# Eight cores, a gated two-layer block: where the sums over the SSM states are transposed, and where the gate z is

## The chip, the cores and the metric

The kernel runs on the 8 cores of one Trainium2 chip. Each core works alone on one batch row's half of the tokens (4 batches of 512 tokens, 256 tokens per core) and writes 256 x 512 outputs; nothing is exchanged. The metric is the device time in microseconds of the slowest core. Engines in the text: PE is TensorE, DVE VectorE, ACT ScalarE, POOL GpSimd, SP the engine that issues most DMAs.

## The reference, cut to what matters

```python
x = x + tanh(g_xattn[0]) * ssm(ctx, z=layernorm(x), ...)        # L0 xattn
x = x + tanh(g_ffn[0]) * ternary_hadamard_ffn(layernorm(x), ...)  # L0 ffn
x = x + tanh(g_xattn[1]) * rope_attention(layernorm(x), ctx, ...) # L1 xattn
x = x + tanh(g_ffn[1]) * ternary_linear(layernorm(x), ...)        # L1 ffn

# ssm: e = 512 channels, n = 16 states, t = 512 tokens
u = silu(conv(in_proj(ctx)));  B, C, dt = x_proj(u)
delta = softplus(dt_proj(dt) + b)
state[e, n] = state[e, n] * exp(delta * A[e, n]) + delta * u * B[n]   # over t
y[e, t] = sum_n state[e, n] * C[n, t]
y = (y + D[e] * u[e, t]) * silu(z[e, t])
return y transposed to [t, e]
```

The reference passes layernorm(x) as z, and the layernorm of one token stands in z as one row along t (x is 512 x 512, so the row index of z is a channel e). The kernel's z is x_all[:, own tokens], normalised with the mean and variance of its partition.

## The kernel before, in words

Channels lie on the 128 partitions in ET = 4 tiles, tokens along the free axis. The SSM is a loop of NSTEP = 64 steps k = 4 n + e (state n, channel tile e), written out by hand on every engine with semaphores between them; nothing but the written order and the waits sets the order of the work. For each step:

- ACT writes the decays exp(delta * A) (L828) into one of three PSUM banks, at most three steps ahead of the scan.
- DVE (L1085, `drive`), or POOL (L1396) for the states in POOL_STATES, multiplies B by delta * u; DVE then runs the recurrence over 512 tokens in one instruction (L1105).
- POOL multiplies the state by C over the core's own 256 tokens (L1388) into one of NPROD = 6 buffers `prod`; DVE does the last two steps (L1112).
- PE replicates row n of B and of C over the partitions (L431); ACT copies C out (L802, `copy_c`). PE also sums the products over n in PSUM (`sum_states`, L446): an identity matmul over a pair of steps, 512 f32 columns, which leaves y with channels on partitions in banks 0 and 1. In PE's order `sum_states(n - 1)` stands between the replication of B(n + 1) and that of C(n + 1).
- Between its exponentials ACT also takes the sums and the roundings of the ternary weights (L734, L739), and DVE cuts them (L1061, L1067): `act_work` and `dve_work` list them by step.

After the last step: ACT has taken SiLU of the normalised z (L836); DVE multiplies y by it, four 128 x 256 pieces (L1118); PE transposes the pieces (L494), eight of 128 x 128, into banks 2 and 3; DVE adds tanh(g) times that to x (L1124) with tokens on partitions, and takes the layernorm's moments (L975, L981). The value projection of the later attention (`project`, L392, four token tiles of two f32 matmuls, each of which the profile shows as two passes of 512 columns) is put around this: tiles 0 and 1 before `sum_states(15)`, tiles 2 and 3 after the transposes. Then PE runs 16 warming matmuls (`keep_warm`, L388), a small transpose of scales (L511), the transposes of the quantised rows (L517), and the hidden groups of the ternary FFN (L527): 16 groups of 16 bf16 matmuls, gate and up in turn. ACT copies the projected values out (L844) and normalises x for the FFN (L840).

## Time and profile before

| | us |
|---|---|
| median of three timed runs (lowest to highest) | 342.88 (342.59 to 346.38) |
| the profiled execution's own time | 343.43 |
| span of its slowest core, core 6 | 341.6 |
| spans of core 5, and of the other six | 341.4, and 337.3 to 338.8 |
| time outside that span | 1.8 |
| scan and products on core 6, first to last product | 47.8 to 171.3 |
| first hidden group of the FFN on core 6 | 185.1 |

The profile is of core 6 unless another is named; its times count from the span's start. Engines are asynchronous, so a share of busy time is an average over stages; for each stage the wait that ends last is what counts. PEclk is the clock that TensorE was granted, 1.00 for 2.4 GHz and 0.50 for 1.2 GHz, as a mean over the stretch.

### The profile page before, as it was taken

The page shows a single profiled execution, that of the slowest core. Times are in us where ns is not written, and L with a number is a line of the kernel's source. Part 1 is how long each engine was busy: PE and PEld are TensorE (multiplying, and loading weights), DVE is VectorE, ACT ScalarE, POOL GpSimd, SP SyncE. Part 2 cuts the span into 40 slices and gives each one's busy share as a digit, 9 for nine tenths or more (in the row PEclk, how much of TensorE's full clock was granted, in tenths as well). Part 3 has the DMA queues.
Part 4 walks back from the last instruction along what each step waited for, and adds up shares of the span by engine and source line. Part 5 has one row for each costly group of instructions (what it writes and reads, how often), then busy time and mean ns, then how long its engine had stood idle before and what let it go on. Part 6 is the DMA issues. An engine that isn't in the chain of part 4 may idle for free.

```text
span 341.6 us, 3876 instructions; the slowest of 8 cores (337.3 to 341.6 us)
## 1 busy us (share of the span) xinstructions
PE 255.0 (75%) x1252; PEld 119.6 (35%) x1252; DVE 272.6 (80%) x410; ACT 196.3 (57%) x268; POOL 160.8 (47%) x176
## 2 busy tenths in 40 slices
PE   5988406574647537657797993778987999999995
PEld 2433301120212211222245973753431344445541
DVE  0697799998998999968969799983369888874675
ACT  1766979696874967857933310064351367766411
POOL 0016533999898998999410679300041111111010
PEclk9898755555765855555888997699997699999999
DMA  6999910051670020000004550094312220000001
GB/s 185 312 274 342 283 52 2 12 235 25 220 236 11 0 88 35 1 0 1 0 4 165 95 88 0 5 224 81 123 32 48 53 52 6 3 1 13 5 2 61
DMA packets 12984, 28.83 MB, mean 84 GB/s; under 512 B 2818, under 2 KB 3778, under 8 KB 11842
## 3 DMA queue, kind: packets, MB, share of 16 engines
q1 hardware_dynamic: 12388, 28.48, 29.3%
q8 instruction: 10, 0.16, 0.2%
q0 software_dynamic: 576, 0.10, 0.2%
q14 instruction: 10, 0.08, 0.1%
HBM read 23.16 MB, written 0.52 MB: 69 GB/s over the span
## 4 chain that ended last, share of the span: by engine, by line
PE 33%; DVE 22%; POOL 16%; issue 11%; ACT 10%; DMA 5%; SPq 1%; POOLq 0%; DVEq 0%
POOL shared L1388 7%; PE ps L639 5%; PE ps L673 5%; DMA work<-in_gate 5%; PE ps L619 4%; DVE work L1105 4%; PE ps L527 4%; POOL down L1396 3%; PE ps L446 3%; POOL work L1396 2%; DVE work L1273 2%; PE ps L565 2%; ACT ps L828 2%; PE ps L388 2%; PE ps L425 2%
## 5 line engine op out<-in xcount | busy, mean ns | idle before, releaser
L446 PE MATMUL ps<-shared,ident_ones 128*128 128x512 f32 x64 | 60.8, 1059 | 38.3 <-POOL shared L1388 33.8
L1388 POOL TENSOR_TENSOR shared<-work 128x256 f32<-128x256 f32 x62 | 53.3, 865 | 16.5 <-DVE work L1105 16.3
L1273 DVE TENSOR_REDUCE work<-ps 128x1 f32<-128x512 f32 x64 | 41.7, 685 | 10.2 <-PE ps L619 9.8
L1105 DVE TENSOR_TENSOR_SCAN work<-ps,work 128x512 f32<-128x512 f32 x36 | 43.1, 1209 | 3.4 <-POOL shared L1388 1.9
L828 ACT ACTIVATE ps<-work,packed 128x512 f32<-128x512 f32 x60 | 39.8, 682 | 7.5 <-DVE work L1105 7.3
L923 ACT ACTIVATE work<-ps 128x1024 f32<-128x1024 f32 x32 | 32.7, 1022 | 19.0 <-PE ps L673 18.6
L446 PEld LDWEIGHTS ps<-shared,ident_ones 128*128 128x128 f32 x64 | 15.9, 299 | 67.0 <-POOL shared L1388 58.4
L1452 POOL DMA_DIRECT2D work<-work x16 | 8.1, 508 | 46.1 <-ACT work L908 40.8
L619 PE MATMUL ps<-work 96*128 96x512 bf16 x64 | 27.0, 428 | 2.9 <-DVE work L1273 2.7
L431 PE MATMUL ps<-work,rows_values 96*128 96x512 bf16 (+1 forms) x32 | 13.2, 469 | 20.5 <-DVE work L1085 10.9
L739 ACT ACTIVATE work<-work,packed,wrec 128x2048 f32<-128x2048 f32 x13 | 27.0, 2088 | 2.5 <-DVE wrec L1056 2.5
L388 PE MATMUL ps<-gate 128*128 128x512 bf16 x104 | 25.1, 394 | 2.9 <-ACT work L872 1.7
L1347 POOL TENSOR_SCALAR small<-small 128x1 f32<-128x1 f32 (+1 forms) x7 | 1.3, 190 | 48.7 <-DVE small L981 48.6
L673 PE MATMUL ps<-work 98*128 98x256 bf16 x128 | 24.2, 281 | 0.0
L639 PE MATMUL ps<-work,rows_values 128*32 128x256 f32 x256 | 20.5, 391 | 0.1
L1085 DVE TENSOR_TENSOR work<-ps,work 128x512 f32<-128x512 f32 x28 | 18.7, 670 | 0.7 <-POOL work L1379 0.7
L1357 POOL TENSOR_TENSOR work<-work 128x512 f32<-128x512 f32 x4 | 5.1, 1270 | 28.9 <-DVE work L1003 28.9
L547 PE MATMUL ps<-had,work 128*128 128x128 f32 x64 | 11.5, 363 | 7.9 <-DVE work L1201 7.9
L1105 DVE TENSOR_TENSOR_SCAN work<-ps,down 128x512 f32<-128x512 f32 x12 | 14.4, 1211 | 3.8 <-POOL shared L1388 3.7
L840 ACT ACTIVATE work<-work,small 128x512 f32<-128x512 f32 x6 | 4.9, 813 | 20.6 <-DVE small L986 20.6
L431 PEld LDWEIGHTS ps<-work,rows_values 96*128 96x128 bf16 x32 | 4.3, 140 | 35.3 <-DVE work L1085 14.5
L673 PEld LDWEIGHTS ps<-work 98*128 98x128 bf16 x128 | 10.4, 100 | 16.7 <-issue 12.6
(209 smaller groups left out, 561.4 us busy)
## 6 DMA issues: line engine op xcount, KB each, us to landing
work<-in_gate SPq DMA_DIRECT2D x2, 2048.0 KB, 21.5
work<-in_up SPq DMA_DIRECT2D x2, 2048.0 KB, 20.1
work<-in_down SPq DMA_DIRECT2D x2, 2048.0 KB, 9.5
work<-work SPq DMA_DIRECT2D x48, 64.0 KB, 2.6
work<-work SPq DMA_DIRECT2D x46, 32.0 KB, 2.0
work<-in_ctx_kv SPq DMA_DIRECT2D x2, 512.0 KB, 6.2
work<-in_x_all SPq DMA_DIRECT2D x1, 1024.0 KB, 21.7
work<-in_w_q SPq DMA_DIRECT2D x1, 1024.0 KB, 6.1
```

The costliest lines, as they stand in the source:

```text
L388: mm(ps[:, bank, :], gate16[:, 0, 0:P], gate16[:, 0, 0:512], start=True, stop=True)
L446: mm(ps[:, e // 2, :], ident, pair, start=n == 0, stop=n == DS - 1).then_inc(ysum, 1)
L619: mm(ps[:, n_max % 2, :], qT[0:KROWS, h, t * P:(t + 1) * P], kT[0:KROWS, h, :], start=True, stop=True).then_inc(st_max, 1)
L639: last = mm(ps[row:row + 32, 6, 0:SQ], vx[:, kt, at:at + 32], pt[:, unit % 4, j, :], start=kt == 0, stop=kt == UNITS - 1)
L673: last = mm(ps[:, slot + j // 2, (j % 2) * SQ:(j % 2 + 1) * SQ], kT[0:KROWS + 2, QUAD * q + j, v * P:(v + 1) * P], qT[0:KROWS + 2, QUAD * ...
L739: f(raw_chunk(w, c), raw_chunk(w, c), ACT.Identity, bias=magic, scale=wrec[:, w:w + 1]).then_inc(w_rounded, 1)
L828: f(decay(k), delta[:, e, :], ACT.Exp, scale=a_neg[:, e, n:n + 1]).then_inc(da_ready, 1)
L923: f(pt[:, unit % 4].rearrange("p j c -> p (j c)"), ps[:, 2 + 2 * (unit % 2):4 + 2 * (unit % 2), :].rearrange("p a c -> p (a c)"), ACT.Exp, ...
L1085: tt(dbu[:, i % 3, :], ps[:, 4 + n % 2, :], du[:, e, :], ALU.mult).then_inc(dbu_done, 1)
L1105: v.tensor_tensor_scan(hs[:, k % 3, :], decay(k), step_input, 0.0, ALU.mult, ALU.add).then_inc(scan_done, 1)
L1273: v.tensor_reduce(mx[:, t, h:h + 1], ps[:, n_max % 2, :], AX.X, ALU.max).then_inc(max_done, 1)
L1388: g.tensor_tensor(prod[:, k % NPROD, :], hs[:, k % 3, S - SQ:S], crep[:, n % 2, :], ALU.mult).then_inc(prod_done, 1)
```

## The change

The products are now summed with tokens on partitions. For every step PE issues two f32 transposes (one per 128 tokens) that accumulate into banks 0 and 1, after both banks are opened by two bf16 matmuls of zeros; the skip term D * u goes in by matmuls with u as the stationary operand. `ysum` and the waits for it count steps and no longer pairs. z is normalised by ACT in the loop (four Identity activations, at steps 55, 56, 57 and 59), transposed by PE into banks 4 and 7 ahead of `sum_states(15)`, and SiLU reads PSUM. DVE's four multiplications become two 128 x 512 ones, which also take tanh(g), and the addition to x is an instruction of its own. All four value tiles are projected after `sum_states(15)`.

```diff
-VALUE_BANKS = (7, 4, 5, 6)
+VALUE_BANKS = (5, 2, 3, 6)
+Z_BANKS = (4, 7)
...
+        spread_work(act_work, "z", None, (55, 56, 57, 59))
...
             def sum_states(n):
                 if n == 0:
                     pe.wait_ge(k_rest, 4)
-                for e in range(0, ET, 2):
+                    for t in range(TQ):
+                        mm(ps[:, t, :].rearrange("p (a c) -> p a c", a=ET), zero16[:], zero16[:].unsqueeze(1).broadcast_to([P, ET, P]), start=True, stop=False)
+                for e in range(ET):
                     k = n * ET + e
-                    for skipped in (e, e + 1):
-                        if n == SKIP_AT[skipped]:
-                            mm(y_sum(skipped), skip_diag[:, skipped, :], u[:, skipped, S - SQ:S], start=False, stop=False)
-                    if k + 1 < NSTEP - LAST:
-                        pe.wait_ge(prod_done, k + 2)
+                    if n == SKIP_AT[e]:
+                        for t in range(TQ):
+                            own = slice(S - SQ + t * P, S - SQ + (t + 1) * P)
+                            mm(ps[:, t, e * P:(e + 1) * P], u[:, e, own], skip_diag[:, e, :], start=False, stop=False)
+                    if k < NSTEP - LAST:
+                        pe.wait_ge(prod_done, k + 1)
                     else:
-                        pe.wait_ge(prod_last, k + 2 - (NSTEP - LAST))
-                    pair = prod[:, k % NPROD:k % NPROD + 2, :].rearrange("p i c -> p (i c)")
-                    mm(ps[:, e // 2, :], ident, pair, start=n == 0, stop=n == DS - 1).then_inc(ysum, 1)
+                        pe.wait_ge(prod_last, k + 1 - (NSTEP - LAST))
+                    for t in range(TQ):
+                        last = mm(ps[:, t, e * P:(e + 1) * P], prod[:, k % NPROD, t * P:(t + 1) * P], ident, is_transpose=True, start=False, stop=k == NSTEP - 1)
+                    last.then_inc(ysum, 1)
...
+            pe.wait_ge(zn_ready, ET)
+            pe.wait_ge(ccopy, DS)
+            for t in range(TQ):
+                for e in range(ET):
+                    last = tr(ps[:, Z_BANKS[t], e * P:(e + 1) * P], sz[:, e, t * P:(t + 1) * P], ident)
+                last.then_inc(zT_ready, 1)
+            sum_states(DS - 1)
             pe.wait_ge(values_loaded, 32)
-            pe.wait_ge(ccopy, DS)
-            project(VALUE_BANKS[0], ctxT, w_v, 2, 0, vproj)
-            project(VALUE_BANKS[1], ctxT, w_v, 2, 1, vproj)
-            sum_states(DS - 1)
-            for e in range(ET):
-                pe.wait_ge(yg_ready, e + 1)
-                for t in range(TQ):
-                    last = tr(ps[:, 2 + t, e * P:(e + 1) * P], yg[:, e, t * P:(t + 1) * P], ident)
-                    if e == ET - 1:
-                        last.then_inc(ytp_ready, 1)
-
             await_b_used(DS - 1)
-            for t in range(2, T):
+            pe.wait_ge(scan_done, NSTEP)
+            for t in range(T):
                 project(VALUE_BANKS[t], ctxT, w_v, 2, t, vproj)
 
             pe.wait_ge(x_ssm, TQ)
-            keep_warm(3, 16)
+            pe.wait_ge(szT_ready, TQ)
+            keep_warm(7, 16)
...
+            def normalise_z(e):
+                act.wait_ge(z_loaded, 16)
+                act.wait_ge(ln_shift, 1)
+                f(sz[:, e, :], sz[:, e, :], ACT.Identity, bias=nmr[0][:, e:e + 1], scale=rstd[0][:, e:e + 1]).then_inc(zn_ready, 1)
...
-            act.wait_ge(z_loaded, 16)
-            act.wait_ge(ln_shift, 1)
-            for e in range(ET):
-                f(sz[:, e, :], sz[:, e, :], ACT.Silu, bias=nmr[0][:, e:e + 1], scale=rstd[0][:, e:e + 1]).then_inc(gate_z, 1)
+            act.wait_ge(zT_ready, TQ)
+            for t in range(TQ):
+                f(szT[:, t, :], ps[:, Z_BANKS[t], :], ACT.Silu).then_inc(szT_ready, 1)
...
-            for e in range(ET):
-                dve.wait_ge(gate_z, e + 1)
-                dve.wait_ge(ysum, (NSTEP - ET + e) // 2 + 1)
-                tt(yg[:, e, :], y_sum(e), sz[:, e, :], ALU.mult).then_inc(yg_ready, 1)
...
+            dve.wait_ge(ysum, NSTEP)
+            for t in range(TQ):
+                dve.wait_ge(szT_ready, t + 1)
+                ins = stt(szT[:, t, :], ps[:, t, :], tg[:, 0:1], szT[:, t, :], ALU.mult, ALU.mult)
+            link(ins)
             dve.wait_ge(x_loaded, 16)
             for t in range(TQ):
-                dve.wait_ge(ytp_ready, t + 1)
-                link(stt(x[:, t, :], ps[:, 2 + t, :], tg[:, 0:1], x[:, t, :], ALU.mult, ALU.add))
+                link(tt(x[:, t, :], szT[:, t, :], x[:, t, :], ALU.add))
                 moments(x, t)
...
-                    pool.wait_ge(ysum, (k - NPROD) // 2 + 1)
+                    pool.wait_ge(ysum, k - NPROD + 1)
```

On PE, from the last states of the scan to the FFN, this stood in the row before (rows_values is the selector that replicates B and C; `shared` holds the products):

```order
L446 MATMUL ps<-shared,ident_ones 128x512 x2
L431 MATMUL ps<-work,rows_values 128x256
L446 MATMUL ps<-shared,ident_ones 128x512 x2
L392 MATMUL ps<-work 128x512 x4
L446 MATMUL ps<-shared,ident_ones 128x512 x2
L494 MATMUL ps<-ident_ones,work 128x128 x8
L392 MATMUL ps<-work 128x512 x4
L388 MATMUL ps<-gate16 128x512 x16
L511 MATMUL ps<-ident_ones,work 128x128 x2
```

And on PE at the same place now (the line numbers are those of the changed file):

```order
L449 MATMUL ps<-ident_ones,shared 128x128 x8
L431 MATMUL ps<-work,rows_values 128x256
L449 MATMUL ps<-ident_ones,shared 128x128 x8
L494 MATMUL ps<-ident_ones,sz 128x128 x8
L449 MATMUL ps<-ident_ones,shared 128x128 x8
L392 MATMUL ps<-work 128x512 x8
L388 MATMUL ps<-gate16 128x512 x16
L512 MATMUL ps<-ident_ones,work 128x128 x2
```

The eight transposes moved from behind the last sum (of y) to ahead of it (of z), and the first four value matmuls from ahead of the last sum to behind it. On ACT, from step 55 to the end of the loop, this stood before (L828 exponentials, L802 copy of C, L739 rounding, L836 SiLU of z, L844 values):

```order
L828 ACTIVATE ps<-work,packed 128x512
L802 ACTIVATE work<-ps 128x256
L828 ACTIVATE ps<-work,packed 128x512 x3
L739 ACTIVATE work<-work,packed,wrec 128x2048
L828 ACTIVATE ps<-work,packed 128x512
L802 ACTIVATE work<-ps 128x256
L828 ACTIVATE ps<-work,packed 128x512 x2
L739 ACTIVATE work<-work,packed,wrec 128x2048
L828 ACTIVATE ps<-work,packed 128x512 x2
L836 ACT_TABLE_LOAD
L836 ACTIVATE sz<-sz,small 128x256 x4
```

And on ACT now, from step 55 to step 59:

```order
L834 ACTIVATE ps<-work,packed 128x512
L802 ACTIVATE sz<-sz,small 128x256
L808 ACTIVATE work<-ps 128x256
L834 ACTIVATE ps<-work,packed 128x512
L802 ACTIVATE sz<-sz,small 128x256
L834 ACTIVATE ps<-work,packed 128x512
L802 ACTIVATE sz<-sz,small 128x256
L834 ACTIVATE ps<-work,packed 128x512
L740 ACTIVATE work<-work,packed,wrec 128x2048
L834 ACTIVATE ps<-work,packed 128x512
L802 ACTIVATE sz<-sz,small 128x256
```

Four activations on z (L802 of the changed file) came in between the exponentials. On DVE, behind the last products (L1112), this stood before:

```order
L1112 TENSOR_TENSOR shared<-work 128x256 x2
L1113 TENSOR_SCALAR small<-wscale,tg 128x1
L1114 TENSOR_SCALAR small<-wscale 128x1
L1118 TENSOR_TENSOR work<-ps,sz 128x256 x4
L1124 SCALAR_TENSOR_TENSOR work<-ps,tg,work 128x512
L975 BN_STATS small<-work 128x6
```

And on DVE now:

```order
L1118 TENSOR_TENSOR shared<-work 128x256 x2
L1119 TENSOR_SCALAR small<-wscale,tg 128x1
L1120 TENSOR_SCALAR small<-wscale 128x1
L1126 SCALAR_TENSOR_TENSOR sz<-ps,tg,sz 128x512 x2
L1130 TENSOR_TENSOR work<-sz,work 128x512
L981 BN_STATS small<-work 128x6
```

The two gating instructions read the sums directly, and no PE work stands between them and the addition.

## Rows read from the trace of the kernel before

**Rows 1.** The chain that ended last, shares of the span by line.

```profile
by line: issue 11.1%; POOL shared L1388 7.0%; PE ps L639 5.4%; PE ps L673 5.2%; DMA work<-in_gate 5.2%; PE ps L619 4.3%; DVE work L1105 4.2%; PE ps L527 3.6%; POOL down L1396 3.4%; PE ps L446 2.6%; POOL work L1396 2.1%; DVE work L1273 2.1%;
```

**Rows 2.** Busy us of each engine in a stretch of the scan, then PEclk, DMA.

```profile
60.00:75.00 15.00, 10.48 (x15) 3.35 (x15) 14.34 (x19) 11.81 (x14) 15.00 (x17) 0.50 0.38 140
```

**Rows 3.** Waits from 47 to 171: who for whom, us in total, times, longest.

```profile
POOL shared L1388 <- DVE work L1105: 16.3, 12, 2.6
...
ACT work L802 <- PE ps L431: 12.4, 6, 3.8
...
DVE work L1105 <- POOL shared L1388: 7.2, 11, 0.8
...
DVE work L1105 <- ACT ps L828: 1.4, 3, 0.6
```

**Rows 4.** Timeline behind the last step: start us, us, engine, line, shapes, count.

```profile
170.55 0.75 DVE L1112 TENSOR_TENSOR shared<-work 128x256 f32<-128x256 f32 x2
...
171.36 2.08 PE L446 MATMUL ps<-shared,ident_ones 128*128 128x512 f32 x2 [2.83 <-DVE shared L1112]
...
173.23 1.67 PE L494 MATMUL ps<-ident_ones,work 128*128 128x128 f32 x8
...
173.54 0.75 DVE L1118 TENSOR_TENSOR work<-ps,sz 128x256 f32<-128x256 f32 x2 [1.39 <-PE ps L446]
...
174.90 0.75 DVE L1124 SCALAR_TENSOR_TENSOR work<-ps,tg,work 128x512 f32<-128x512 f32 x1 [0.61 <-PE ps L494]
...
178.00 0.18 DVE L981 BATCH_NORM_AGGREGATE small<-small 128x2 f32<-128x6 f32 x1
```

**Rows 5.** Timeline of PE from the value projection to the FFN.

```profile
174.73 3.60 PE L392 MATMUL ps<-work 128*128 128x512 f32 x8
...
178.17 3.62 PE L388 MATMUL ps<-gate 128*128 128x512 bf16 x16
...
182.87 0.68 PE L511 MATMUL ps<-ident_ones,work 128*128 128x128 f32 x4 [1.08 <-issue]
...
183.92 0.38 PE L517 MATMUL ps<-ident,work 128*128 128x128 bf16 x4 [0.37 <-DVE work L990]
...
185.08 1.91 PE L527 MATMUL ps<-work,gate 128*128 128x128 bf16 x16
...
186.78 1.72 PE L527 MATMUL ps<-work,up 128*128 128x128 bf16 x16
...
188.34 1.06 PE L527 MATMUL ps<-work,gate 128*128 128x128 bf16 x16
```

**Rows 6.** Stretches of 2 us behind the scan, columns as in rows 2.

```profile
172.00:174.00 2.00, 2.00 (x6) 0.89 (x4) 0.61 (x3) 1.08 (x3) 0.00 (x0) 0.50 0.00 0
174.00:176.00 2.00, 2.00 (x9) 1.25 (x8) 1.36 (x3) 0.00 (x0) 0.00 (x0) 0.87 0.04 8
...
186.00:188.00 2.00, 2.00 (x22) 2.00 (x20) 1.86 (x3) 0.07 (x1) 0.00 (x0) 0.50 0.29 55
```

**Rows 7.** Sixteen f32 transposes of the keys, and the clock in their second half.

```profile
36.95 2.63 PE L400 MATMUL ps<-ident_ones,work 128*128 128x128 f32 x16
...
38.00:40.00 2.00, 2.00 (x9) 1.31 (x7) 1.30 (x3) 2.00 (x4) 1.82 (x3) 0.50 0.89 280
```

**Rows 8.** Timeline of ACT near the end of the loop.

```profile
155.62 2.10 ACT L739 ACTIVATE work<-work,packed,wrec 128x2048 f32<-128x2048 f32 x1 [0.83 <-DVE wrec L1056]
...
166.08 2.08 ACT L836 ACTIVATE sz<-sz,small 128x256 f32<-128x256 f32 x4
```

**Rows 9.** PE on core 7: last y sum, values, warming matmuls, first hidden group.

```profile
168.63 2.08 PE L446 MATMUL ps<-shared,ident_ones 128*128 128x512 f32 x2 [3.23 <-DVE shared L1112]
...
172.21 4.67 PE L392 MATMUL ps<-work 128*128 128x512 f32 x8
...
176.72 3.62 PE L388 MATMUL ps<-gate 128*128 128x512 bf16 x16
...
182.49 1.05 PE L527 MATMUL ps<-work,gate 128*128 128x128 bf16 x16
```

More of the change, by code:

```diff
@@ L94, in gated_layers @@
         sz = sb("sz", [P, ET, SQ])
+        zero16 = sb("zero16", [P, P], BF16)
         gate16 = sb("gate16", [P, 4, DFF], BF16)
@@ L146, in gated_layers @@
         dbu, hs, crep, prod = f32(46, 3, S), f32(52, 3, S), f32(58, 2, SQ), f32(0, NPROD, SQ, of=shared)
-        yg = f32(46, ET, SQ)
+        szT = sz[:].rearrange("p e c -> p (e c)").rearrange("p (t c) -> p t c", t=TQ)
         fin_place = fin16[:].rearrange("p k n -> p (k n)").bitcast(F32)
@@ L274, in gated_layers @@
             bn_done ln_stats ln_var ln_rstd ln_shift v_step a_step
-            inproj conv0 conv_done u_ready gate_z xdbl_ready bc_hi bc_r1 bc_mid bc_mid2 bc_lo dtlo_ready
+            inproj conv0 conv_done u_ready xdbl_ready bc_hi bc_r1 bc_mid bc_mid2 bc_lo dtlo_ready
             dt_ps sp_abs sp_relu sp_ready delta_ready du_ready before_ready masked warm_ready
-            brep_ready crep_ready ccopy da_ready dbu_done pool_dbu_done bcopy scan_done prod_done prod_last ysum yg_ready ytp_ready x_ssm
+            brep_ready crep_ready ccopy da_ready dbu_done pool_dbu_done bcopy scan_done prod_done prod_last ysum zn_ready zT_ready szT_ready x_ssm
             xn_ready xq_ready xqT_ps xqT_ready adq_ready sbc_ready srep_ps srep_ready gate_ps up_ps gate_scaled silu_done
@@ L287, in gated_layers @@
          bn_done, ln_stats, ln_var, ln_rstd, ln_shift, v_step, a_step,
-         inproj, conv0, conv_done, u_ready, gate_z, xdbl_ready, bc_hi, bc_r1, bc_mid, bc_mid2, bc_lo, dtlo_ready,
+         inproj, conv0, conv_done, u_ready, xdbl_ready, bc_hi, bc_r1, bc_mid, bc_mid2, bc_lo, dtlo_ready,
          dt_ps, sp_abs, sp_relu, sp_ready, delta_ready, du_ready, before_ready, masked, warm_ready,
-         brep_ready, crep_ready, ccopy, da_ready, dbu_done, pool_dbu_done, bcopy, scan_done, prod_done, prod_last, ysum, yg_ready, ytp_ready, x_ssm,
+         brep_ready, crep_ready, ccopy, da_ready, dbu_done, pool_dbu_done, bcopy, scan_done, prod_done, prod_last, ysum, zn_ready, zT_ready, szT_ready, x_ssm,
          xn_ready, xq_ready, xqT_ps, xqT_ready, adq_ready, sbc_ready, srep_ps, srep_ready, gate_ps, up_ps, gate_scaled, silu_done,
@@ L810, in copy_b @@
                 f(brep[i % 2], ps[:, 4 + n % 2, :], ACT.Copy).then_inc(bcopy, 1)
-            weight_work = {"sum": sum_chunk, "round": round_chunk,
+            weight_work = {"sum": sum_chunk, "round": round_chunk, "z": lambda _, e: normalise_z(e),
                            "hi": lambda _, i: split_hi(k_parts, i, k_moved, 0, k_hi),
@@ L951, in _ @@
             v.memset(gate16[:, 0, 0:512], 0.0).then_inc(warm_ready, 1)
+            v.memset(zero16[:], 0.0).then_inc(warm_ready, 1)
             dve.wait_ge(packed_loaded, 16)
@@ L1110, in _ @@
                 dve.wait_ge(ccopy, DS)
-                dve.wait_ge(ysum, (k - NPROD) // 2 + 1)
+                dve.wait_ge(ysum, k - NPROD + 1)
                 tt(prod[:, k % NPROD, :], hs[:, k % 3, S - SQ:S], crep[:, (DS - 1) % 2, :], ALU.mult).then_inc(prod_last, 1)
```

3 lines of the change are left out of this document (removed).

## The prediction, made before the changed kernel ran

> **What bounds the kernel now.** I read the chain of work that ended last first. It is spread thin: the largest single line is POOL's product by C with 7.0%, the sums on PE have 2.6%, that is 8.9 us of 341.6 [rows 1]. So a stage has to be asked what waits in it, and there are two that the change touches.
>
> The scan: in a typical stretch POOL is busy 15.00 of 15 us and DVE 14.34, while PE has 10.48 at half clock [rows 2]. The list of waits says the same: DVE and POOL wait for each other (POOL 16.3 us for the scan, DVE 7.2 for POOL), and neither has a row in which it waits for PE's sums. PE is felt only round a corner: ACT waits 12.4 us for the replicated C, which stands behind the sums in PE's queue, and of that 1.4 us arrive at DVE, as late decays [rows 3].
>
> The end of the scan: here everything is in one line. The last products start at 170.55, the last pair sum takes PE 2.08 us, DVE idles 1.39 before its second two multiplications, PE's eight transposes take 1.67, and only at 174.90 does x get its first tile; the second tile's moments end at 178.18 [rows 4]. PE meanwhile projects values (eight passes, 174.73 to 178.17), warms (16 matmuls), waits 1.08 for the scales and 0.37 for quantised rows, and begins the FFN's hidden groups at 185.08 [rows 5]. In that stage the clock matters as much as the waits: it is 0.50 in 172 to 174, rises at about 174.5 (0.87 over the next stretch: 0.52 us at half), and is down again in 186 to 188 [rows 6], so that the first two hidden groups last 1.91 and 1.72 us where the third lasts 1.06, as does the first on core 7 (1.05) [rows 5, 9].
>
> **The change part by part.** The sum is made against the profiled execution, 343.43; the median of the runs lies 0.55 below it, and I take that off at the end.
>
> *Sums in the scan.* Per state, four f32 passes (two pairs of 2.08, 4.2 us) become eight transposes, about 0.21 each by the eight of y [rows 4], 1.7 us, on an engine that neither DVE nor POOL waits for. POOL's finer wait for free product buffers is worth nothing, since it had no wait there. What can come back is the C row: it stands behind two transposes instead of a 2.08 us pair sum, over 1 us earlier per state. That removes at most the 1.4 us of DVE behind ACT; where POOL is full it buys nothing. A loss is hardly possible: the matmuls of zeros run once, ahead of the first product's sum, in PE's idle time. I take -0.5, with ends 0 and -1.4.
>
> *z in the loop.* Four activations on 128 x 256 with the operands of the present SiLU, 0.52 each (2.08 for four, [rows 8]), 2.1 us in all. The exponentials of the next steps queue behind them. The cover is ACT's waiting: behind the exponential of step 58 it idles 0.83 for the scale of the third weight [rows 8], and the other two sit where it waits for C [rows 3]. ACT runs up to three steps ahead, so about 1 us of delay at steps 56 to 58 does not reach the scan. If that cover were gone the price would be 1 us; I take 0. The eight transposes of z run before the last sum, when PE is idle; SiLU from PSUM, two of 128 x 512, replaces four of half the size, and is followed by the same 4 us of rounding, so 0.
>
> *The tail on DVE.* After the last product (171.30) PE owes two transposes: 0.4 us by the rate of rows 4, at most 0.9 with load and drain, so the sums stand at 172.2. DVE then runs two multiplications of 0.75, and per tile an addition (at most the same 0.75) with its moments. One tile costs 1.6 now too (from 174.90 to the second's end at 178.18 are two), so the second tile's moments end at 172.2 + 1.5 + 3.3 = 177.0, where they ended at 178.18: 1.2 us earlier [rows 4].
>
> *PE's queue behind the scan.* That gain is not delivered, because PE now has the longer line. All 16 value passes lie behind the last sum, where eight did, and the warming, the scales, the quantised rows and the hidden groups are queued behind them. At full clock a pass costs 0.43 (174.73 to 178.17 for eight), at half clock 0.86. The stretch begins at half clock. Its rise came 3.2 us after the last sum's start on core 6 (171.36 to 174.5). On core 7 the eight passes took 4.67 against 3.60, which is 2.5 passes at the half clock, 2.1 us into a projection that began 3.6 us after the sum: 5.7 us [rows 5, 6, 9]. I take 4.0, nearer to core 6, as nothing waits inside the new stretch. So: 16 x 0.43 = 6.9, plus half of 4.0, is 8.9, ending at 181.1; 16 warming matmuls 3.5 make 184.6. From the scales' matmul to the first hidden group are 185.08 - 182.87 = 2.21 less the 0.37 of waiting for DVE, 1.84 [rows 5]: the hidden groups begin at 186.4, 1.4 us later than now (1.0 and 2.2 for the two ends).
>
> *The clock of the hidden groups.* On core 6 the FFN began 3.3 us after the last warming matmul's end (181.79 to 185.08) and ran its first two groups at half clock; on core 7 it was 2.2 us (180.34 to 182.49) and the first group took the full-clock 1.05 [rows 5, 9]. In the changed kernel the scales, the quantised rows and the hidden groups follow the warming at once, 1.84 us. I therefore expect the full clock there, and the slowest core gets back 1.91 + 1.72 - 2 x 1.06 = 1.5 us.
>
> Transposes and the clock: sixteen f32 transposes back to back begin at 36.95, and in 38 to 40, with PE busy all 2.00 us, the clock is 0.50 [rows 7]. So transposes do not keep the clock up here, and a loop and a tail of transposes leave the value passes to start at 1.2 GHz. The Trainium skill says the same of them (TensorE: Matmul & The Clock Gate, Part 4: PE-mode transpose): transpose mode does not count as activity as matmuls do, so the full clock does not engage for it. This speaks against the change; the trace agrees in that one stretch, with 0.50. By the rule the sum stands as it is; if transposes did count, it would be the third case below.
>
> Sum: scan -0.5, hidden groups 1.4 later, clock -1.5: -0.6 (from -1.9 to +0.7). 343.43 - 0.6 = 342.8, and less 0.55 a median of **342.3**.
>
> **The rivals.**
> 1. *The queue without the give-back, slower.* The 1.4 us stay and the clock is not regained, because it falls all the same, or because the core that ends last is one that never lost it. -0.5 + 1.4 = +0.9, and with the late rise +1.7: 343.8 to 344.6. For it: core 7 has no clock to regain. Against: core 6 ends last, 2.8 us behind all cores but core 5, and it has lost it. The PEclk of the first two hidden groups decides: at 0.50 this case holds.
> 2. *PE's sums did bind the scan.* 8.9 us of the chain less the 2.08 of the tail are 6.8; a pair sum of 2.08 becomes 0.9, which returns 3.9: with -0.1 for the rest, 338.9. Against it stand the waits, which know no row of DVE or POOL for PE.
> 3. *The clock is full when the values begin.* Then 6.9 + 3.5 + 1.84 end at 184.4, 0.6 earlier than now, and DVE, 1.2 us earlier, allows it: -0.5 - 0.6 - 1.5 = -2.6, 340.3. Rows 7 speak against it.
> 4. *The clock never rises in that stretch.* Value passes 13.8 and warming 7 us: +8 to +9, 351. No core shows so long a stretch at half clock there.
>
> **How the numbers follow.** Forecast 0.52; rival 1 0.22; rival 2 0.08; rival 3 0.10; rival 4 0.03; anything else 0.05. The forecast's own range is 341.0 to 343.6; with rivals 1 and 3 it becomes 340.0 to 345.0, which leaves out rivals 2, 4 and the rest. A change of 2% is 6.9 us, about what a measurement of this kernel can tell from no change; only rival 4 and parts of the rest reach it: faster 0.03, within 0.93, slower 0.04.
>
> **What would show it.** In the new profile: from the last product to the second tile's moments 6.5 us instead of 7.6; a projection of 16 passes of 8.5 to 9.7 us, begun at PEclk 0.50; no idle PE between the warming and the scales; the first two hidden groups of 1.06 each, begun about 15.9 us after the last products, where it was 14.5; the scan from first product to last within 1.4 us of 123.5. I would be wrong if the scan moved by more, if DVE and not PE came last ahead of the hidden groups, or if a later stage took up or doubled the difference.

## The result, and the profile of the changed kernel

The changed kernel takes 345.34 us (median of 12 runs, 343.33 to 351.96) where the kernel before, run beside it, takes 342.88 us (median of 12, 340.99 to 346.38). The ratio is 1.0058, 95% interval 1.0032 to 1.0083: 2.0 us slower by this ratio (the medians lie 2.5 us apart), inside the 2% that count as no change, but on the other side of the forecast of 342.3 and just above the range's end of 345.0. Ratios are taken from the runs in the chip's fast state alone, without slower ones such as that of 351.96 us. The profiled execution took 344.52 us, with a span of 342.7 on core 3.

The chain of waits has the new lines. The values' projection (L392) now stands in it with 5% and the warming matmuls (L388) with 4%, neither of which was among the lines of [rows 1]; 9.2 and 3.5 us of these lie in one piece behind the scan. Of the sums only the last four transposes are left in it, 1.1 us:

```profile
POOL shared L1394 6%; PE ps L640 5%; DVE work L1111 5%; PE ps L674 5%; PE ps L392 5%; PE ps L620 4%; PE ps L388 4%; POOL down L1402 3%; PE ps L528 3%; PE ps L409 3%; POOL work L1402 2%; DVE work L1279 2%; DMA shared<-in_w_in 2%; PE ps L566 2%; ACT work L740 2%
```

The end of the scan, core 3, to be held against [rows 4]. Columns: start, duration (us), engine, line, operation, count, and the idle time ahead with what ended it:

```profile
170.27 0.75 DVE L1118 TENSOR_TENSOR shared<-work 128x256 f32<-128x256 f32 x2
170.74 1.11 PE L449 MATMUL ps<-ident_ones,shared 128*128 128x128 f32 x4 [4.29 <-DVE shared L1118]
...
171.65 9.41 PE L392 MATMUL ps<-work 128*128 128x512 f32 x16
171.90 1.41 DVE L1126 SCALAR_TENSOR_TENSOR sz<-ps,tg,sz 128x512 f32<-128x512 f32 x2 [0.69 <-PE ps L449]
173.34 0.69 DVE L1130 TENSOR_TENSOR work<-sz,work 128x512 f32<-128x512 f32 x1
...
176.31 0.18 DVE L987 BATCH_NORM_AGGREGATE small<-small 128x2 f32<-128x6 f32 x1
```

From the last products to the second tile's moments it is 176.49 - 170.27 = 6.2 us (7.6 before, 6.5 forecast). PE runs 9.4 us of values over that, and the queue behind it goes on:

```profile
184.35 0.61 PE L512 MATMUL ps<-ident_ones,work 128*128 128x128 f32 x4
184.80 0.61 PE L518 MATMUL ps<-ident,work 128*128 128x128 bf16 x8
186.01 1.05 PE L528 MATMUL ps<-work,gate 128*128 128x128 bf16 x16 [0.61 <-ACT work L866]
186.91 1.06 PE L528 MATMUL ps<-work,up 128*128 128x128 bf16 x16
```

No idle time stands ahead of the scales (1.08 us in [rows 5]), the hidden groups begin 15.7 us after the last products, and both first groups have the full clock's 1.06 us. In stretches of 2 us (busy us of PE, PEld, DVE, ACT, POOL, then PEclk, DMA share and GB/s) the clock rises during 176 to 178 (0.89 is 0.44 of 2 us at half, so at 176.4, 4.8 us into the values; 4.0 forecast), and then something new is seen behind the second of the FFN's two Hadamard products (matmuls with a fixed matrix, L548):

```profile
174.00:176.00 2.00, 2.00 (x4) 0.76 (x3) 1.90 (x5) 0.60 (x1) 0.85 (x2) 0.50 0.00 0
176.00:178.00 2.00, 2.00 (x6) 0.93 (x5) 1.06 (x5) 0.33 (x1) 0.97 (x3) 0.89 0.00 0
186.00:188.00 2.00, 1.99 (x36) 2.00 (x37) 0.77 (x2) 0.45 (x2) 0.00 (x0) 1.00 0.60 119
222.00:224.00 2.00, 0.20 (x2) 0.01 (x1) 1.86 (x7) 0.83 (x1) 0.00 (x0) 1.00 0.39 135
224.00:226.00 2.00, 0.47 (x2) 0.20 (x3) 1.90 (x5) 1.47 (x2) 0.00 (x0) 0.56 1.05 406
226.00:228.00 2.00, 2.00 (x6) 0.69 (x5) 1.97 (x6) 1.56 (x2) 0.00 (x0) 0.50 1.10 158
```

PE is idle from 222.2 to 225.5 there, and the clock falls from 1.00 to 0.50. On the same core of the kernel before the clock did not fall there (the seven warming matmuls L388 take 1.69 us, those of the changed kernel 3.17): the Hadamard product itself ran partly at half clock, 5.47 us for 3.84, and left PE a gap of 1.70 us instead of 3.32:

```profile
215.04 5.47 PE L547 MATMUL ps<-had,work 128*128 128x128 f32 x32 [1.89 <-DVE work L1201]
222.22 1.69 PE L388 MATMUL ps<-gate 128*128 128x512 bf16 x7 [1.70 <-ACT work L872]
```

```profile
218.36 3.84 PE L548 MATMUL ps<-had,work 128*128 128x128 f32 x32 [2.54 <-DVE work L1207]
...
225.53 3.17 PE L388 MATMUL ps<-gate 128*128 128x512 bf16 x7 [3.32 <-ACT work L877]
```

The first fence is the kernel before, the second the changed one, both core 3.

A table by stage makes the sum. Each number is the mean over the eight cores of one profiled execution, from the starts of the first product by C, the last products, the first hidden group, the first Hadamard product, the first down projection, the first and the last score product of the maxima, and from the end of the span:

| kernel | scan | last products to hidden groups | hidden to Hadamard | Hadamard to down | down to scores | scores | rest | sum without the scan |
|---|---|---|---|---|---|---|---|---|
| before | 122.76 | 14.49 | 24.75 | 19.88 | 24.98 | 50.11 | 35.91 | 170.12 |
| after | 122.85 | 15.49 | 24.26 | 20.44 | 24.90 | 50.48 | 35.96 | 171.53 |
| difference | +0.09 | +1.00 | -0.49 | +0.56 | -0.08 | +0.37 | +0.05 | +1.41 |

+1.41 and +0.09 are 1.5 us of the 2.0 measured (its interval is 1.1 to 2.8). The time ahead of the first product is left out. By core it is 44.8 to 47.8 us before and 45.0 to 47.4 after, so that it has much to do with which core ends last: cores 5 and 6 of the kernel before begin their products 1.4 to 3.0 us later than the others. The stage "hidden to Hadamard" took 25.6 to 25.8 us on cores 0, 5 and 6 before and 24.2 on the others; after, 24.1 to 24.6 on all. The stage "Hadamard to down" took 19.8 on seven cores before and 20.3 on core 5; after, it takes 21.3 on cores 2, 3 and 7 and 20.3 on core 0, and just these four have the longest spans (341.2 to 342.7, the others 338.4 to 339.4).

### The profile page after: what moved, and what is told of

Its sections match the earlier page's. It is cut to its first block, busy times and chain, and to the rows that moved or that the text cites. A ratio compares the mean times of both kernels' runs of the same rounds, so it can differ in the third digit from the quotient of the medians.

```text
span 342.7 us, 4026 instructions; the slowest of 8 cores (338.4 to 342.7 us)
## 1 busy us (share of the span) xinstructions
PE 240.4 (70%) x1326; PEld 125.4 (37%) x1326; DVE 272.8 (80%) x409; ACT 197.7 (58%) x270; POOL 161.6 (47%) x176
## 4 chain that ended last, share of the span: by engine, by line
PE 40%; DVE 20%; POOL 14%; issue 12%; ACT 9%; DMA 2%; POOLq 0%; DVEq 0%; SPq 0%
POOL shared L1394 6%; PE ps L640 5%; DVE work L1111 5%; PE ps L674 5%; PE ps L392 5%; PE ps L620 4%; PE ps L388 4%; POOL down L1402 3%; PE ps L528 3%; PE ps L409 3%; POOL work L1402 2%; DVE work L1279 2%; DMA shared<-in_w_in 2%; PE ps L566 2%; ACT work L740 2%
## 5 line engine op out<-in xcount | busy, mean ns | idle before, releaser
L449 PE MATMUL ps<-ident_ones,shared 128*128 128x128 f32 x128 | 41.5, 441 | 48.9 <-POOL shared L1394 44.4
L1394 POOL TENSOR_TENSOR shared<-work 128x256 f32<-128x256 f32 x62 | 53.2, 863 | 16.5 <-DVE work L1111 16.3
L449 PEld LDWEIGHTS ps<-ident_ones,shared 128*128 128x128 f32 x128 | 20.6, 209 | 71.5 <-POOL shared L1394 63.8
L388 PE MATMUL ps<-gate 128*128 128x512 bf16 x104 | 27.5, 422 | 4.5 <-ACT work L877 3.3
L431 PE MATMUL ps<-work,rows_values 96*128 96x512 bf16 (+1 forms) x32 | 14.1, 500 | 23.3 <-DVE work L1091 13.9
L1353 POOL TENSOR_SCALAR small<-small 128x1 f32<-128x1 f32 (+1 forms) x7 | 2.0, 286 | 48.4 <-DVE small L987 48.4
L392 PE MATMUL ps<-work 128*128 128x512 f32 x32 | 17.7, 705 | 0.0
L388 PEld LDWEIGHTS ps<-gate 128*128 128x128 bf16 x104 | 10.7, 106 | 18.4 <-issue 5.0
L548 PE MATMUL ps<-had,work 128*128 128x128 f32 x64 | 9.5, 318 | 8.4 <-DVE work L1207 8.4
```

What stands on the lines that cost most here:

```text
L388: mm(ps[:, bank, :], gate16[:, 0, 0:P], gate16[:, 0, 0:512], start=True, stop=True)
L392: last = mm(ps[:, bank, :], lhs[:, k, t * P:(t + 1) * P], w[:, k, :], start=k == 0, stop=k == n - 1)
L449: last = mm(ps[:, t, e * P:(e + 1) * P], prod[:, k % NPROD, t * P:(t + 1) * P], ident, is_transpose=True, start=False, stop=k == NSTEP - 1)
L1394: g.tensor_tensor(prod[:, k % NPROD, :], hs[:, k % 3, S - SQ:S], crep[:, n % 2, :], ALU.mult).then_inc(prod_done, 1)
```

## The experiments

Three theories were stated. **Q**: PE's queue behind the scan, all values and the warming behind the last sum, costs the time. **S**: the transposing sums themselves cost it. **C**: the clock in the later stages decides, lost and regained by how long PE idles. The tables below have the same stages (the scan and the two that do not move left out). Each comparison of 5 rounds has its own runs of the kernel before beside it, with medians of 342.9 to 343.3 us.

| kernel | last products to hidden groups | hidden to Hadamard | Hadamard to down | scores | sum without the scan | ratio to before, 95% |
|---|---|---|---|---|---|---|
| before | 14.49 | 24.75 | 19.88 | 50.11 | 170.12 | |
| after | 15.49 | 24.26 | 20.44 | 50.48 | 171.53 | 1.0058 (1.0032 to 1.0083) |
| values early | 13.60 | 25.24 | 19.86 | 50.67 | 170.19 | 1.0008 (0.9976 to 1.0039) |
| before, values late | 17.27 | 24.38 | 20.01 | 50.41 | 172.91 | 1.0097 (1.0058 to 1.0135) |
| 8 warming matmuls | 13.71 | 24.15 | 20.00 | 50.12 | 168.82 | 0.9975 (0.9946 to 1.0004) |
| padded scan | 15.19 | 24.19 | 20.25 | 50.45 | 170.96 | one time, 342.96 us |
| values early, 24 warming | 13.54 | 24.21 | 20.01 | 50.70 | 169.31 | 0.9975 (0.9948 to 1.0002) |
| longer Hadamard | 15.39 | 24.17 | 19.80 | 50.96 | 171.18 | 1.0058 (1.0028 to 1.0087) |
| before, 20 warming | 14.44 | 24.14 | 19.90 | 50.09 | 169.40 | 0.9992 (0.9961 to 1.0022) |
| 8 warming, longer Hadamard | 13.78 | 24.28 | 20.26 | 50.74 | 169.94 | 1.0001 (0.9978 to 1.0024) |
| after, filled scores | 15.55 | 24.29 | 20.19 | 48.04 | 168.91 | 1.0006 (0.9989 to 1.0023) |
| before, filled scores | 14.04 | 24.77 | 20.01 | 47.81 | 167.84 | 0.9922 (0.9895 to 0.9950) |
| 8 warming, filled scores | 13.80 | 24.26 | 20.26 | 47.99 | 167.17 | 0.9952 (0.9917 to 0.9988) |
| values early, 24 warming, filled scores | 13.33 | 24.21 | 20.12 | 47.94 | 166.50 | 0.9908 (0.9882 to 0.9935) |

**Values early.** In the changed kernel, the first two value tiles are projected ahead of the last step's sums, while PE waits for the last products:

```diff
-VALUE_BANKS = (5, 2, 3, 6)
+VALUE_BANKS = (4, 7, 5, 6)
...
+            pe.wait_ge(values_loaded, 32)
+            pe.wait_ge(szT_ready, TQ)
+            for t in range(2):
+                project(VALUE_BANKS[t], ctxT, w_v, 2, t, vproj)
             sum_states(DS - 1)
...
-            for t in range(T):
+            for t in range(2, T):
                 project(VALUE_BANKS[t], ctxT, w_v, 2, t, vproj)
...
-            keep_warm(7, 16)
+            keep_warm(3, 16)
...
+            pe.wait_ge(vcopy, 2)
```

> The changed kernel, with value tiles 0 and 1 projected ahead of the last state's sums, as soon as SiLU has read the transposed z. Theory Q (PE's queue behind the scan is what the change costs): from the last products to the first hidden group 15.5 us (mean of the cores in the changed kernel) falls to 13.5 to 14.3, where DVE's line comes last; ratio to the kernel before 0.995 to 1.001. Rival S (the transposing sums themselves cost it) and rival C (only the clock of later stages costs it, the start of the hidden groups does not matter): ratio stays at 1.006 within 0.002, under S with that distance still at 15 or more.

The queue went from 15.49 to 13.60 us, as Q says. But the hidden groups lost the clock on six of eight cores (25.3 to 25.8 us). PE on core 3:

```profile
174.77 3.63 PE L388 MATMUL ps<-gate 128*128 128x512 bf16 x16 [0.38 <-DVEq L1135]
180.28 0.68 PE L515 MATMUL ps<-ident_ones,work 128*128 128x128 f32 x4 [1.88 <-issue]
...
182.51 1.91 PE L531 MATMUL ps<-work,gate 128*128 128x128 bf16 x16
184.21 1.66 PE L531 MATMUL ps<-work,up 128*128 128x128 bf16 x16
```

The warming now ends 1.88 us too early, and the first groups take 1.91 and 1.66 us, as in [rows 5]. So the shorter queue gained 1.9 us and the clock took back 1.0 in the next stage (24.26 to 25.24). This is C beside Q.

**Before, values late.** In the kernel before, only the order of the first two value tiles is changed: they go behind the eight transposes of y.

```diff
-            project(VALUE_BANKS[0], ctxT, w_v, 2, 0, vproj)
-            project(VALUE_BANKS[1], ctxT, w_v, 2, 1, vproj)
             sum_states(DS - 1)
...
-            for t in range(2, T):
+            for t in range(T):
                 project(VALUE_BANKS[t], ctxT, w_v, 2, t, vproj)
```

> The kernel before, with nothing changed but the place of value tiles 0 and 1: behind the transposes of y, with tiles 2 and 3. Theory Q: eight passes of 0.43 more in PE's line, 3.4 us, of which about 1.5 were waiting before: the hidden groups start 1.5 to 2.0 us later than 14.5 after the last products; ratio 1.003 to 1.007. Rival S: 1.000 within 0.002, since no sum is changed. Rival C: between, as the clock falls.

PE on core 0:

```profile
170.47 2.07 PE L446 MATMUL ps<-shared,ident_ones 128*128 128x512 f32 x2 [3.17 <-DVE shared L1110]
172.33 1.91 PE L492 MATMUL ps<-ident_ones,work 128*128 128x128 f32 x8
174.04 7.12 PE L392 MATMUL ps<-work 128*128 128x512 f32 x16
```

With the old sums and the old tail, the late values alone cost 2.8 us in the stage (more than the 1.5 to 2.0 expected) and 0.97% of the time. Part of the excess is a granted clock of 0.81 that most of its cores show in this stage; cores 0 and 1, which do not, take 16.5 and 17.2 us where they took 14.6 and 14.7. S is not needed for a loss of this kind.

**8 warming matmuls** in the changed kernel:

```diff
-            keep_warm(7, 16)
+            keep_warm(7, 8)
```

> The changed kernel with 8 warming matmuls instead of 16 behind the value projection. Theory Q: PE's line is 1.7 us shorter at full clock, the hidden groups start at 13.9 to 14.2 instead of 15.5, and the clock holds over the short gap: ratio 1.000 to 1.003. Rival S: 1.006. Rival C: the start comes forward but the first two hidden groups fall back to half clock on most cores (1.5 us), ratio 1.004 to 1.008.

PE on core 4:

```profile
171.04 9.23 PE L392 MATMUL ps<-work 128*128 128x512 f32 x16
180.11 1.89 PE L388 MATMUL ps<-gate 128*128 128x512 bf16 x8
181.83 0.61 PE L512 MATMUL ps<-ident_ones,work 128*128 128x128 f32 x4
...
183.49 1.05 PE L528 MATMUL ps<-work,gate 128*128 128x128 bf16 x16 [0.42 <-ACT work L866]
```

Eight matmuls of 0.22 us fewer shorten the stage by 1.8 us, one for one: even with half the warming PE's queue still comes last on six cores, and only on cores 0 and 1 does PE wait for DVE's quantised rows, 0.26 and 0.39 us. All cores keep the full clock in the hidden groups. The ratio falls from 1.0058 to 0.9975, that is 2.8 us. Of the 2.7 by which the stages without the scan became shorter, 1.8 are the queue; the others are clock falls behind it that came less often in this execution (0.4 behind the Hadamard product, 0.4 in the scores). Q is shown for its stage: the length of that queue sets when the hidden groups begin, and it can be cut.

**Padded scan.** In the changed kernel, two matmuls of zeros are added to the sums of each step in all states but the last two, so that PE has more to do in the scan than before (busy 78.1 us from 47 to 171 on core 3; 56.7 in the changed kernel, 72.1 in the kernel before):

```diff
+                    if n < DS - 2:
+                        for t in range(TQ):
+                            last = mm(ps[:, t, :].rearrange("p (a c) -> p a c", a=ET), zero16[:], zero16[:].unsqueeze(1).broadcast_to([P, ET, P]), start=False, stop=False)
                     last.then_inc(ysum, 1)
```

> The changed kernel with two added matmuls of zeros (128 x 512 bf16, which add nothing to the sums) behind each step's two transposes, in states 0 to 13: PE's work per state grows by 8 x 0.43, 3.4 us. Theory Q: PE does not bind the scan, first to last product stays at 122.9 within 0.3 us on every core. Rival S (PE's sums bind the scan, so that their price shows there): first to last product grows by 3 us or more.

The scan is 122.9 us on every core (122.8 without), so it does not feel PE. The same stretch of the scan on core 3, first the changed kernel, then the padded one (columns as above):

```profile
60.00:75.00 15.00, 8.06 (x27) 4.53 (x27) 14.34 (x18) 12.01 (x14) 15.00 (x17) 0.50 0.40 140
```

```profile
60.00:75.00 15.00, 9.16 (x40) 5.09 (x40) 14.34 (x17) 13.03 (x17) 15.00 (x16) 0.89 0.37 140
```

PE's work and its clock (0.50 and 0.89) differ; DVE's 14.34 and POOL's 15.00 do not, nor did they in [rows 2]. That speaks against S and against the second rival of the prediction.

**Values early, 24 warming matmuls.** The first experiment with its idle time filled:

```diff
-            keep_warm(3, 16)
+            keep_warm(3, 24)
```

> The kernel after, with the first two value tiles projected ahead of the last step's sums (as in the run with the values early) and 24 warming matmuls instead of 16 ahead of the scales. Theory C (the clock of the later stages decides what the queue saves): with values early and 16 warming matmuls PE idled 1.9 us ahead of the scales and six of eight cores ran the first hidden groups at half clock (25.3 to 25.8 us from the first hidden group to the first Hadamard); with the idle time filled this is 24.1 to 24.5 on all cores, last products to first hidden group stays at 13.4 to 13.9, and the ratio to before is 0.995 to 0.999. Theory Q alone (only the queue's length matters): the 24 cost nothing and gain nothing, ratio 1.000 to 1.002 as with 16.

```profile
176.72 5.35 PE L388 MATMUL ps<-gate 128*128 128x512 bf16 x24 [0.38 <-DVEq L1135]
182.22 0.68 PE L515 MATMUL ps<-ident_ones,work 128*128 128x128 f32 x4 [0.15 <-issue]
...
184.44 1.05 PE L531 MATMUL ps<-work,gate 128*128 128x128 bf16 x16
185.33 1.06 PE L531 MATMUL ps<-work,up 128*128 128x128 bf16 x16
```

On core 3 the gap ahead of the scales is 0.15 us, and the first groups take 1.05 and 1.06; the stage is 24.2 on all eight cores, the queue no longer (13.54). The eight matmuls cost nothing and returned 1.0 us, as C expected. The ratio went from 1.0008 to 0.9975, with intervals that overlap.

**Before, 20 warming matmuls.** The same in the kernel before (`keep_warm(3, 20)` for 16):

> The kernel before with 20 warming matmuls instead of 16 ahead of the scales. Theory C: cores 0, 5 and 6, which idled about 1.1 us there and lost the clock, go from 25.7 us to 24.2 from the first hidden group to the first Hadamard; the other cores pay 0.5 to 0.9 us in the queue. The mean of the eight falls by 0 to 0.3 us, ratio 0.998 to 1.002. If the slow first groups of these cores have nothing to do with the idle time, they stay at 25.7 and the ratio is 1.001 to 1.003.

All eight cores now take 24.1 to 24.2 us from hidden groups to Hadamard; the queue did not grow in the mean (14.44). So the slow groups of the kernel before were the gap ahead of the scales, and they could be had back without the change. The time, 0.9992 (0.9961 to 1.0022), does not tell this from no change.

**Longer Hadamard.** In the changed kernel, the last four blocks of the second Hadamard product are computed three times over:

```diff
                     for o in range(odd, OT, 2):
+                        if odd and t and o == OT // 2 + 1:
+                            for again in 2 * list(range(o, OT, 2)):
+                                mm(ps[:, 4 * t + again // 4, (again % 4) * P:(again % 4 + 1) * P], fa[:, again, t * P:(t + 1) * P], had[:], start=True, stop=True)
                         last = mm(ps[:, 4 * t + o // 4, (o % 4) * P:(o % 4 + 1) * P], fa[:, o, t * P:(t + 1) * P], had[:], start=True, stop=True)
```

> The kernel after, with the last four blocks of the second Hadamard product computed three times over (same values), so that PE works until 224.1 us instead of 222.2 on core 3 and idles 1.4 us instead of 3.3 ahead of the next warming matmuls. DVE reads these blocks at 224.3 at the earliest. Theory C: the clock no longer falls there; first Hadamard to first down projection 19.8 to 20.0 us on all cores (after: 21.3 on cores 2, 3 and 7, 20.4 in the mean), and the ratio to before falls from 1.006 to 1.001 to 1.004. If that stage is longer for another reason (DVE, transfers) it stays at 20.3 to 20.5 or grows by the time added, and the ratio stays at 1.005 or above.

The stage is 19.8 us on all eight cores, so its length was the clock's fall. The ratio did not move at all (1.0058). Most of the time came back in the scores: 50.96 us in the mean (50.48 without), 51.0 to 51.2 on six cores, 50.4 and 50.6 on two. On core 5, one of the six, the clock is at 0.50 for 13.7 us there, by the share of the half clock in each row (0.06, 1, 1, 1 and 0.36 of 4 us):

```profile
252.00:256.00 4.00, 2.60 (x10) 0.61 (x7) 3.30 (x6) 0.00 (x0) 0.67 (x1) 0.97 0.21 56
256.00:260.00 4.00, 3.40 (x8) 0.65 (x7) 3.48 (x7) 1.53 (x2) 0.55 (x1) 0.50 0.21 53
260.00:264.00 4.00, 3.22 (x7) 0.71 (x7) 3.66 (x6) 0.13 (x1) 0.51 (x1) 0.50 0.22 55
264.00:268.00 4.00, 4.00 (x19) 1.93 (x20) 3.04 (x6) 1.82 (x3) 0.50 (x1) 0.50 0.20 51
268.00:272.00 4.00, 4.00 (x36) 1.45 (x28) 2.64 (x6) 2.00 (x3) 0.51 (x1) 0.82 0.21 49
```

C holds for its stage and fails as a sum: what the clock gives in one stage it may take in a later one.

**8 warming matmuls with the longer Hadamard** (both edits above):

> The kernel after with 8 warming matmuls instead of 16 ahead of the scales and the longer second Hadamard product of the other run: both of the places at which the kernel after lost time to PE's queue or clock. Theory Q with C: last products to first hidden group 13.7, first hidden group to Hadamard 24.2, Hadamard to down projection 19.8 on all cores, ratio 0.994 to 0.998, the fastest of the kernels made of the change. If the two do not add, 0.998 to 1.002.

The two were not seen to add. Cores 0, 2 and 3 lost the clock all the same (20.9 to 21.2 us), now in the gap between the two Hadamard products, so that the longer second one ran at half clock itself, and the scores took 50.74. The ratio is 1.0001 where eight warming matmuls alone gave 0.9975; the intervals overlap, so that no gain from the longer product is seen, and a loss cannot be told from nothing.

**Filled scores.** In the first 16 score products PE waits 0.2 us of every 0.6 for DVE's maxima, and in every kernel so far the clock falls there on every core. A warming matmul behind each fills the wait:

```diff
                        start=True, stop=True).then_inc(st_max, 1)
+                    if n_max < PREFILL:
+                        keep_warm(2, 1)
                     n_max += 1
```

The changed kernel with it:

> The kernel after with one warming matmul behind each of the first 16 score products, so that PE does not idle 0.2 us of every 0.6 us there. Theory C for the scores: in the kernel after the half clock lasts 10 to 14 us there and the stage takes 50.1 to 51.1 us by core (50.48 in the mean, 50.11 before) only because of where that stretch lies; kept from falling there, the stage is the same on all cores and at least 0.5 us shorter (49 to 50 us), and the ratio to before falls from 1.006 to 1.000 to 1.004. If the clock falls all the same, the warming matmuls bind the first scores at half clock and the stage grows by 1 to 3 us, ratio 1.008 to 1.015.

The kernel before with it:

> The kernel before with the same warming matmuls in its first 16 score products. Theory C: the stage gets the same length as in the kernel after with them, so that the scores no longer differ between the two, ratio 0.994 to 0.999 to the kernel before; what is left between this and the kernel after with them is PE's queue ahead of the hidden groups and the fall behind the second Hadamard product (1.0 to 1.5 us). If the clock falls all the same: ratio 1.003 to 1.010.

The same stretch as above, core 5 of the changed kernel with filled scores:

```profile
252.00:256.00 4.00, 3.87 (x15) 0.78 (x13) 3.99 (x7) 0.00 (x0) 0.00 (x0) 1.00 0.21 54
256.00:260.00 4.00, 3.49 (x15) 0.87 (x14) 3.96 (x8) 1.66 (x2) 1.06 (x2) 1.00 0.21 52
260.00:264.00 4.00, 3.92 (x20) 1.26 (x18) 4.00 (x8) 1.12 (x2) 0.00 (x0) 1.00 0.22 56
```

With the filler no core of either kernel falls to half clock there, and the stage takes 48.04 us (50.48 without) and 47.81 in the kernel before (50.11): 2.4 and 2.3 us, more than expected. So the clock's fall cost the scores that much, and with it held, the two kernels differ by 0.23 us there instead of 0.37. They still differ in time, 1.0006 against 0.9922, which is 2.9 us with intervals that do not meet. The queue is the largest difference between their stages, 1.51 us (15.55 against 14.04); the hidden groups have -0.48, the Hadamard stage +0.18. All stages without the scan differ by 1.07 us, so that these profiles show the queue's part but leave most of the other half of the 2.9 open.

**8 warming matmuls with filled scores**, and **values early, 24 warming matmuls and filled scores**, the versions that the experiments point to:

> The kernel after with 8 warming matmuls ahead of the scales (the shortest queue so far, ratio 0.9975) and with those in the first 16 score products. Theories Q and C add up: 13.7 us from the last products to the first hidden group, the scores as in the two other kernels with them, ratio 0.991 to 0.996, faster than both kernels. If one gives back what the other gains: 0.997 to 1.000.

> The kernel after with the first two value tiles ahead of the last sums, 24 warming matmuls (both as in the run with the values early and 24 warming), and one warming matmul behind each of the first 16 score products. That run took 13.2 to 13.3 us from the last products to the first hidden group on six cores, where the kernel before takes 14.5, and 24.2 to the first Hadamard; the runs with filled scores took 47.7 to 48.5 us there. If the two add: ratio to before 0.988 to 0.994, the fastest version, by 0.2 to 1.0 us ahead of the kernel before with filled scores (0.9922). If the fall behind the second Hadamard product or the scores give it back: 0.993 to 0.997.

The first has 0.9952, near the upper end of what was expected; by the stages it is 2.95 us shorter than the kernel before, by the ratio 1.6. The second has the lowest time of all: 339.31 us, ratio 0.9908, with 13.33 us to the hidden groups, 24.2 on all cores to the Hadamard product and 47.94 in the scores. But the kernel before with filled scores has 0.9922, and the intervals overlap by most of their width: nearly all of the gain is the scores' clock, and the change's shorter tail, with its queue repaired, is worth too little to be told from nothing.

In three of the profiled executions (8 warming matmuls, values early with 24, before with 20) one core's scan took 126.2 to 126.3 us. The last of them has the scan of the kernel before, so it is not the change. In all three it is one instruction of DVE, the first cut of the gate's weights, which takes 6.7 us there and 1.64 on other cores. From the run with 8 warming matmuls, core 3 and then core 2:

```profile
73.62 6.69 DVE L1067 TENSOR_SCALAR gate<-work 128x2048 bf16<-128x2048 f32 x1
```

```profile
74.21 1.64 DVE L1067 TENSOR_SCALAR gate<-work 128x2048 bf16<-128x2048 f32 x1
```

Why it is slow there is open, and the sums above leave the scan out for that reason.

## Why the prediction was wrong, step by step

- **The scan, -0.5.** It gave nothing (+0.09; the ends were 0 and -1.4). The C row did come earlier, and ACT's wait for it fell, as the lists of waits from 47 to 171 us show on core 3, first before, then after (in [rows 3] core 6 has 12.4 and 1.4):

```profile
ACT work L802 <- PE ps L431: 12.2, 4, 3.9
ACT ps L828 <- DVE work L1105: 7.6, 9, 2.0
```

```profile
ACT ps L834 <- DVE work L1111: 10.0, 10, 2.2
ACT work L808 <- PE ps L431: 8.8, 5, 2.8
```

  ACT waits 3.4 us less for PE and 2.4 more for DVE, and DVE's wait for ACT stays: 2.2 us in 4 waits in both. So the earlier row reached ACT, but not DVE. The end 0 of the term was the right value.
- **z in the loop, 0.** Nothing of it is seen in the scan's length. Right as far as that shows.
- **The tail on DVE.** 6.2 us for the forecast 6.5, and the gain was not delivered, as forecast.
- **PE's queue.** Sixteen passes at 9.41 us (forecast 8.5 to 9.7, begun at 0.50), no gap ahead of the scales, hidden groups 15.7 us after the last products on core 3 (15.9 forecast), 15.49 in the mean of the cores. The mechanism was right, and the size lies at the lower end: +1.0 in the mean for +1.4 (ends 1.0 and 2.2). That eight matmuls less give 1.8 us, and that the late values alone cost the kernel before 2.8, shows it. The clock is a part of this queue: the sixteen passes take 8.0 to 9.5 us by core, 9.0 in the mean, where 16 x 0.43 at the full clock would be 6.9, so about 2.1 us are the half clock at their start (2.0 forecast). In the kernel before with late values, where they begin later, they take 7.0 to 8.2.
- **The clock of the hidden groups, -1.5.** This is the step that failed: "the slowest core gets back 1.91 + 1.72 - 2 x 1.06 = 1.5 us." The groups did get the full clock on core 3 (1.05 and 1.06 us), and the stage takes 24.1 to 24.6 us on every core. What was wrong is that the step was carried into the time in full, with nothing put against it for the clock in the stages behind. Set the slowest core before (6) against the slowest after (3), one execution each: the queue +1.2, the hidden groups -1.5, Hadamard to down +1.5, all the rest together -0.2, which is the +1.1 between the spans of 341.6 and 342.7. So the 1.5 us came, and were charged again one stage further on. In the mean of the cores the groups gave 0.49, as only cores 0, 5 and 6 had lost the clock, and the stages behind took +0.56 and +0.37. Core 0 had lost the clock like core 6 and yet ended 2.8 us ahead of it: I had read one profiled core as the time of the kernel, though its late start had put it last. The kernel before with 20 warming matmuls prices the step by itself: with the clock held on all eight cores it is 0.3 us faster (interval from 1.3 faster to 0.8 slower), not 1.5.
- **The rivals.** The time is nearest to the first, "the queue without the give-back" (343.8 to 344.6; measured 345.34, and 342.88 x 1.0058 is 344.9). Its deciding mark was not met: I wrote that the PEclk of the first two hidden groups decides, at 0.50, and it was 1.00. The second falls with the padded scan. The third (clock full when the values begin) falls with the 0.50 in the rows of 174 to 176. The fourth did not occur; its terms (13.8, 7 and 1.84 from 172.2, less 0.5) add up to +9.3, and not to the +8 to +9 that I gave.
- **The range.** It left out that a later stage could lose what this one gains, though the text names it among what would make it wrong. With 0.6 us for it, the upper end would have held. It also took 2% for about what a measurement of this kernel can tell from no change; the interval here is 0.25% to either side.

What is shown: the values and the warming queued on PE behind the scan make the hidden groups begin 1.0 us later in the changed kernel, and this can be had back (warming halved: 1.8 us in the stage, 2.8 in the time) or brought about without the change (values late in the kernel before: 2.8 us in the stage). With the clock held in the scores there are 2.9 us between the two kernels, of which the queue is 1.5. The clock's fall in the scores is shown in the time too (1.0058 to 1.0006 with the filler, and 0.9922 for the kernel before), but it comes to both kernels. What is shown for its own stage but not for the sum: the clock's fall behind the second Hadamard product. What stays open: where the rest of the 2.0 us is, and whether that fall behind the Hadamard product follows from the change. Of the ten kernels made from the changed one six have 20.1 us or more in that stage, the four made from the kernel before 19.9 to 20.0; but no run sets the moment at which the Hadamard products begin by itself, and the cores on which the fall comes differ from kernel to kernel.

## What to carry to other kernels

When a change shortens one engine's tail, count what another engine has queued over the same stretch; here DVE came 1.4 us sooner and PE 1.0 us later, and PE was last. Do not credit a regained clock as time until it is seen on all cores and through the stages behind it: here a Hadamard product that ran faster left PE idle for 3.3 us instead of 1.7, and the clock fell in that gap. Look for the engine that waits a little in every step, as PE did in the scores: a filler there made that stage 2.3 to 2.4 us shorter in both kernels, more than the whole change moved the time.

## What the runs showed of the hardware that I had not expected

- The granted clock also stood at 0.81 for about 15 us at a time, on two neighbouring cores and not on the other two of their die: cores 0 and 1 of the changed kernel from about 180 to 195 us, cores 0 and 1 of the kernel before with filled scores from about 244 to 259. (There the stage from down projection to scores took 26.2 us, 24.9 to 25.1 elsewhere.) Earlier, from about 20 to 35 us, all four cores 0 to 3 of the changed kernel show it. A hidden group of 1.06 us takes 1.22 at it, as on core 6 of the kernel before with late values:

```profile
186.07 1.21 PE L525 MATMUL ps<-work,gate 128*128 128x128 bf16 x16 [0.53 <-ACT work L859]
187.10 1.22 PE L525 MATMUL ps<-work,up 128*128 128x128 bf16 x16
```

  The Trainium skill (TensorE: Matmul & The Clock Gate, Part 1) tells of a limiter at 13/16 of the clock, 0.8125, that takes a whole die once three of its cores run dense matmuls. The level agrees with the trace's 0.81, and the whole die agrees with the stretch from 20 to 35 us; it does not with that from 180 to 195, where cores 2 and 3 have 1.00.
- f32 transposes can be summed in PSUM at 1.11 us for four at half clock (L449 above), where a pair sum by matmuls took 2.08 [rows 4]. PE's busy time in 60 to 75 us fell from 10.48 (core 6, [rows 2]) to 8.06 (core 3), both at a granted clock of 0.50, and the padded scan's 9.16 ran at 0.89: three loads of PE, and the same scan to 0.15 us.
